# Attention kernel: a quad's PV product in single matmuls, half of it behind the last sigmoid; image writes of row 0 spread over the first stage

### Which function is being tuned?

```python
x = x + 0.5 * ffn(layernorm(x))            # ffn: three 128x128 products, then tanh
h = layernorm(x)
q, k, v = h @ Wq.T + bq, h @ Wk.T + bk, h @ Wv.T + bv     # 16 heads of 8
sim = q @ k.T / sqrt(8) / (abs(temperature) + 0.1)
scores = sum(alpha[h, f] * sin(2*pi * sim / freq[f] + phi[h, f]) for f in range(5))
w = sigmoid(scores); w = w / (w.sum(-1) + 1e-10)
x = x + layernorm(w @ v @ Wo.T + bo) * gamma + beta
x = x + 0.5 * ffn(layernorm(x))
```

### Which lines change?

In stage B a quad's second half of PV (t = 2, 3) is issued as eight single matmuls, one behind each of sets 2 to 9; the first half (t = 0, 1) of the second quad is issued in the half itself, behind its last sigmoid. The first quad's pieces each wait for one more sigmoid. Values are issued one matmul per set, projections in two halves of 256 columns, two sets apart. In stage A the layernorm of x1 moves from ScalarE (with a shift computed on GpSimd) to VectorE, SyncE's pipeline is unrolled over all rows, and the image writes of row 0 are issued at steps 10 to 14 instead of all at step 16.

```diff
-            def first_pairs(row, turn, j):
-                if isinstance(row, int) and row == B - NS:
-                    write_image(0, 0)
-                    write_image(0, 1)
+            def first_images(row, turn, j):
+                if row == IMAGES_FROM:
+                    write_queries(0, 0)
+                if row == IMAGES_FROM + 1:
+                    write_keys(0, 0)
+                if row == IMAGES_FROM + 2:
+                    write_keys(0, 1)
+                if row == IMAGES_FROM + 3:
                     sp.wait_ge(b_cst, IMAGE_CONSTS * 16)
                     sp.wait_ge(s_ones, 5)
                     load_pair(0, 0)
+                if row == IMAGES_FROM + 4:
                     load_pair(0, 1)
+                    write_image(0, 1)
+            IMAGES_FROM = 10
             pipelined(sp, (...
-                           (6, first_hT), (4, first_pairs)))
+                           (6, first_hT), (0, first_images)), peeled=B // NS)
...
-            def attend(b, q, t):
+            def attend(b, q, t, heads=range(G)):
                 bank = (BK_B, BK_A)[q % QPH]
-                if t == 0:
-                    pe.wait_ge(b_sig, b * UNITS_ROW + G * (q + 1))
-                for g in range(G):
+                for g in heads:
                     mm = nc.tensor.matmul(ps[R * g:R * (g + 1), bank, :], v_s[:, t, q * G + g, :],
                                           acc[:, (q % QPH) * G + g, L * t:L * (t + 1)],
                                           start=(t == 0), stop=(t == TC - 1))
...
-            PIECES = tuple(set_of(m * BLOCKS) for m in (2, 4, 5, 7))
+            EARLY = 2
+            PIECES_FROM = SETS
+            PIECES = [(t, g) for t in range(EARLY, TC) for g in range(G)]
...
-                        if s in PIECES and not (first and half == 0):
-                            attend(pb, pq, PIECES.index(s))
+                        if PIECES_FROM <= s < PIECES_FROM + len(PIECES) and not (first and half == 0):
+                            t, g = PIECES[s - PIECES_FROM]
+                            attend(pb, pq, t, (g,))
+                        if VALUES_FROM <= s < VALUES_FROM + TC and not end:
...
+                            values(BK_A, nh, s - VALUES_FROM)
...
                     for t in range(TC):
+                        pe.wait_ge(b_sig, b * UNITS_ROW + half * UNITS + G + t)
                         attend(b, QPH * half, t)
...
+                    pe.wait_ge(b_sig, b * UNITS_ROW + (half + 1) * UNITS)
+                    for t in range(TC if end else EARLY):
+                        attend(b, QPH * half + 1, t)
...
             pipelined(act, ((1, normalise(xn, lambda j: xin[j], 0, a_n1)),
-                            (4, normalise(hn, lambda j: x1t[j], 1, a_n2)),
...
+            def normalise_x1(row, turn, j):
+                dve.wait_ge(m_rstd[1], row + 1)
+                for t in range(TC):
+                    last = nc.vector.tensor_scalar(hn[j][:, t, :], x1t[j][:, t, :], mv[:, j, 1, t, 0:1], rstd[:, j, 1, t:t + 1],
+                                                   ALU.subtract, ALU.mult)
+                last.then_inc(a_n2, 1)
```

More of the change, by code:

```diff
@@ L254, in pipelined @@
                         work(step - lag, (step - lag) // NS, (step - lag) % NS)
[L255 to L258, removed]
+            if peeled < B // NS:
+                with eng.Fori(peeled, B // NS) as i:
+                    for j in range(NS):
+                        for lag, work in stages:
+                            work(i * NS + (j - lag), i + (j - lag) // NS, (j - lag) % NS)
             for step in range(B, B + max(lag for lag, _ in stages)):
@@ L387, in first_hT, with write_queries @@
                     sp.dma_start(hT[:, :], hT_d[0]).then_inc(b_h, 16)
-            def write_image(n, part):
+            def write_queries(n, part):
                 heads = slice(part * H // 2, (part + 1) * H // 2)
@@ L398, in write_image, with write_keys @@
                     sp.dma_start(q_d[heads, HD * at:HD * (at + 1)].rearrange("h r f l -> h r (f l)"), src).then_inc(b_img[part], 16)
+            def write_keys(part, c):
+                heads = slice(part * H // 2, (part + 1) * H // 2)
+                rows_p = slice(part * P // 2, (part + 1) * P // 2)
+                for at, n_k in ((0, 2 * c), (1, 2 * c), (2, 2 * c + 1)):
+                    sp.dma_start(k_d[heads, c, HD * at:HD * (at + 1), :],
+                                 k_sp[rows_p, n_k, :].bitcast(F32)).then_inc(b_img[part], 16)
+            def write_image(n, part):
+                write_queries(n, part)
                 for c in range(2):
-                    for at, n_k in ((0, 2 * c), (1, 2 * c), (2, 2 * c + 1)):
-                        sp.dma_start(k_d[heads, c, HD * at:HD * (at + 1), :],
-                                     k_sp[rows_p, n_k, :].bitcast(F32)).then_inc(b_img[part], 16)
+                    write_keys(part, c)
             def load_pair(n, pair):
@@ L582, in spread_tables, with transposes @@
                                  start=True, stop=True).then_inc(s_wps, 1)
-            def transposes(src, bank, ready, done):
+            def transposes(src, bank, ready, done, copied=None):
                 def work(row, turn, j):
                     pe.wait_ge(ready, row + 1)
+                    if copied and not (isinstance(row, int) and row < 2):
+                        pe.wait_ge(copied, row - 1)
                     for t in range(TC):
@@ L607, in feed_forward, with project, project_keys, project_queries @@
                 return work
[L609 to L623, removed]
+            def project(bank, n, part, done):
+                cols = slice(part * L // 2, (part + 1) * L // 2)
+                mm = nc.tensor.matmul(ps[:, bank, cols], wqk[:, n, :], hT[:, cols], start=True, stop=True)
+                if part == 1:
+                    mm.then_inc(done, 1)
+            def project_keys(b, part):
+                if part == 0:
+                    pe.wait_ge(b_h, (b + 1) * 16)
+                project(BK_B, 1, part, b_kps)
+            def project_queries(part):
+                project(BK_A, 0, part, b_qps)
+            def values(bank, half, t):
+                mm = nc.tensor.matmul(ps[:, bank, VH * t:VH * (t + 1)], hT[:, P * t:P * (t + 1)],
+                                      wvT[:, VH * half:VH * (half + 1)], start=True, stop=True)
+                if t == TC - 1:
+                    mm.then_inc(b_vps, 1)
             def first_projections(row, turn, j):
@@ L628, in first_projections @@
                     pe.wait_ge(s_tables, 1)
-                    project_keys(0)
-                    project_queries(0)
-                    values(V_FIRST, 0)
+                    for part in range(2):
+                        project_keys(0, part)
+                    for part in range(2):
+                        project_queries(part)
+                    for t in range(TC):
+                        values(V_FIRST, 0, t)
             pipelined(pe, ((2, feed_forward(A_FF, a_c1, a_ff)),
@@ L636, in _ @@
                            (1, spread_tables),
-                           (4, transposes(hn, A_TR, a_n2, a_t2)),
+                           (4, transposes(hn, A_TR, a_n2, a_t2, a_c2)),
                            (0, first_projections)), peeled=2)
@@ L665, in attend @@
                                           start=(t == 0), stop=(t == TC - 1))
-                if t == TC - 1:
-                    mm.then_inc(b_pv, 1)
-            PIECES = tuple(set_of(m * BLOCKS) for m in (2, 4, 5, 7))
-            VALUES_AT, KEYS_AT, QUERIES_AT = (set_of(m * BLOCKS) for m in (19, 27, 32))
+                    if t == TC - 1 and g == G - 1:
+                        mm.then_inc(b_pv, 1)
+            EARLY = 2
+            PIECES_FROM = SETS
+            PIECES = [(t, g) for t in range(EARLY, TC) for g in range(G)]
+            VALUES_FROM, KEYS_FROM, QUERIES_FROM = (set_of(m * BLOCKS) for m in (18, 27, 32))
             def row(b, first, last):
@@ L680, in row @@
                         angle_set(b, half, s)
-                        if s == PIECES[0]:
+                        if s == PIECES_FROM:
                             pe.wait_ge(b_v, n_half + 1)
-                            if half == 1 and not last:
-                                pe.wait_ge(b_xq, b + 2)
-                        if s in PIECES and not (first and half == 0):
-                            attend(pb, pq, PIECES.index(s))
[L688 to L698, removed]
+                        if PIECES_FROM <= s < PIECES_FROM + len(PIECES) and not (first and half == 0):
+                            t, g = PIECES[s - PIECES_FROM]
+                            attend(pb, pq, t, (g,))
+                        if VALUES_FROM <= s < VALUES_FROM + TC and not end:
+                            if s == VALUES_FROM:
+                                if first and half == 0:
+                                    pe.wait_ge(b_xq, 1)
+                                else:
```

(26 more changed lines are left out.)

### What does the profiler show before the change?

One profiled execution on the slowest core, in us unless ns is written; L12 is line 12 of the kernel. 1 busy time (PEld: TensorE's weight loads), 2 busy tenths in 40 slices (PEclk: granted clock), 3 DMA queues, 4 the chain that ended last, 5 costly groups with the idle time before them and its releaser, 6 DMA issues.

```text
span 3265.8 us, 31415 instructions
## 1 busy us (share of the span) xinstructions
PE 2207.8 (68%) x8129; PEld 1094.0 (33%) x8129; DVE 2669.8 (82%) x2158; ACT 3032.3 (93%) x2390; POOL 109.9 (3%) x153
## 2 busy tenths in 40 slices
PE   5467766666676666666676666677666666667658
PEld 4333333333333332333333333333333233333236
DVE  5298787878888787879878787888878787987767
ACT  5599999999999999999999999999999999999966
POOL 3100000000000000000000000000000000000025
PEclk8699998898999889889988988899988988998975
DMA  3535343434434343343534343443434434353233
GB/s 117 177 82 141 69 108 96 101 94 102 126 76 122 75 109 97 96 113 82 142 68 106 97 100 92 102 126 74 122 77 107 100 96 113 82 139 68 60 103 107
DMA packets 95399, 331.67 MB, mean 102 GB/s; under 512 B 24059, under 2 KB 25090, under 8 KB 72706
## 3 DMA queue, kind: packets, MB, share of 16 engines
q1 hardware_dynamic: 95362, 331.24, 40.6%
HBM read 223.42 MB, written 107.74 MB: 101 GB/s over the span
## 4 chain that ended last, share of the span: by engine, by line
ACT 57%; issue 16%; PE 13%; DVE 9%; SPq 2%; ACTq 1%; DMA 1%; POOL 0%; DVEq 0%; POOLq 0%
ACT sins L822 42%; ACT acc L829 11%; DVE acc L1032 8%; PE ps L653 8%; PE ps L663 3%; ACT L829 1%; ACT L822 1%; ACT acc L781 1%; PE ps L621 1%; SPq L401 1%; ACTq L820 1%; PE ps L589 1%; PE ps L604 0%; DVE sins L910 0%; PE ps L727 0%
## 5 line engine op out<-in xcount | busy, mean ns | idle before, releaser
L822 ACT ACTIVATE sins<-ps 128x1536 f32<-128x1536 f32 (+1 forms) x1728 | 2317.9, 1501 | 95.2 <-PE ps L653 94.4
L653 PE MATMUL ps<-qt,kt 128*128 128x512 f32 x5120 | 1683.3, 442 | 748.9 <-ACT sins L822 685.6
L1032 DVE SCALAR_TENSOR_TENSOR acc<-acc,ratio,sins 128x2048 f32<-128x2048 f32 x768 | 1748.1, 2343 | 0.0
L653 PEld LDWEIGHTS ps<-qt,kt 128*128 128x128 f32 x5120 | 867.3, 195 | 1629.3 <-ACT sins L822 1437.7
L1032 DVE SCALAR_TENSOR_TENSOR acc<-sins,ratio 128x2048 f32<-128x2048 f32 x256 | 592.7, 2346 | 380.5 <-ACT sins L822 380.4
L663 PE MATMUL ps<-acc,v_s 128*32 128x512 f32 x2048 | 345.2, 797 | 231.1 <-ACT acc L829 231.1
L829 ACT ACTIVATE acc<-acc,alpha_s 128x2048 f32<-128x2048 f32 x256 | 488.0, 1989 | 0.4
L663 PEld LDWEIGHTS ps<-acc,v_s 128*32 128x32 f32 x2048 | 62.4, 135 | 416.5 <-ACT acc L829 231.0
L1041 DVE COPY o_sb<-ps 128x512 f32<-128x512 f32 x64 | 43.8, 685 | 137.6 <-PE ps L663 137.6
L759 POOL TENSOR_TENSOR acc<-acc,gb_bc 128x512 f32<-128x512 f32 x16 | 20.7, 1295 | 3038.5 <-DMA acc<-x_scratch 3038.1
L781 ACT ACTIVATE acc<-acc,sins 128x128 f32<-128x128 f32 x192 | 77.6, 484 | 31.5 <-POOL sins L750 31.3
(11 more groups left out here) (93 smaller groups left out, 517.8 us busy)
## 6 DMA issues: line engine op xcount, KB each, us to landing
qt<-q_image SPq DMA_DIRECT2D x512, 320.0 KB, 5.8
q_image<-q_hi SPq DMA_DIRECT2D x64, 640.0 KB
kt<-k_image SPq DMA_DIRECT2D x256, 128.0 KB, 6.8
k_image<-k_sp SPq DMA_DIRECT2D x192, 128.0 KB
q_image<-q_lo SPq DMA_DIRECT2D x32, 640.0 KB
acc<-in_L_attn_x SPq DMA_DIRECT2D x16, 256.0 KB, 2.8
x_scratch<-acc SPq DMA_DIRECT2D x16, 256.0 KB, 3.0
hT_scratch<-acc SPq DMA_DIRECT2D x16, 256.0 KB, 3.2
```

What stands on the lines that cost most here:

```text
L653: mm = nc.tensor.matmul(ps[:, (s % SETS) * BANKS_SET + i, :], kt[:, slot, a, P * kb:P * (kb + 1)], qt[:, slot, f, :], start=True, stop=True)
L822: act.activation(ring[:, at:at + hi - lo, :], ps[:, bank:bank + hi - lo, :], ACT.Sin, scale=-TWO_PI_DOWN).then_inc(b_sin, 1)
L1032: ins = nc.vector.scalar_tensor_tensor(out=acc[:, unit, :], in0=before, scalar=ratio[:, h, f - 1:f], in1=sins[:, m % SINS, :], op0=ALU.mul ...
```

### What were the times without the change?

| | us |
|---|---|
| profiled execution, its own time | 3267.58 |
| its span in the trace | 3265.8 |
| ACT (ScalarE) busy | 3032.3 (93%) |
| DVE (VectorE) busy | 2669.8 (82%) |
| PE (TensorE) busy | 2207.8 (68%) |
| sines L822, busy | 2317.9, 1728 of them |
| idle of ACT ahead of a sine, released by PE L653 | 94.4 |
| PV matmuls L663, busy | 345.2, 2048 records |
| stage A, until the last copy of ACT begins | 153.4 |

### What did the forecast say?

The prediction took ScalarE to set the pace in stage B. From 3267.5 us it subtracted 47 us for stage B and 22 us for stage A, giving 3198 us, range 3165 to 3235.

### What happened to the run time?

Change in run time: +0.42%.

The changed kernel takes 3280.25 us (median of 6 runs, 3276.47 to 3285.32) against 3266.09 us before (6 runs): a ratio of 1.0042, 95% interval 1.0029 to 1.0055. It is slower by 14 us, where 3198 us was forecast.

A forecast was written before the change was run, and what follows sets the result against it.

The forecast's parts named there:

- ScalarE sets the pace and loses time only at the start of a half: Stage B: 44 sines run without wait at 1.33 us each; ScalarE waits for TensorE only at half starts, 3.0 us average.
- two pieces behind the last sigmoid keep TensorE at full clock into the next half: Stage B, end of a half: two more pieces let TensorE enter the next at full clock, removing 3.0 us of waits.
- each single costs 0.23 us, eight of them 1.5 us: Stage B sets: 1.56 us around a projection against 1.33; eight singles, less 0.3 us slack, add 1.5 us per half.
- 3.0 us per half would be saved: Stage B, start of a half: ScalarE's waits for TensorE, 94.0 us over 31 halves, would vanish.
- 47 us less: Stage B: 3.0 us saved minus 1.5 us for singles, net 1.5 us per half over 31 halves.
- spreading the image writes would gain 22 us of the 34.84 us wait in stage A: Stage A: spread writes overlap rows 10 to 15; later loads still queue behind them, so only 22 us counted as gained.
- the other side: Slower case, chance 0.04: half clock into the singles, and x loads queue behind writes so stage A wins nothing; 3298 us.

### Why was the prediction wrong?

**What set the outcome.** The eight lone PV matmuls, each of which is a visit of TensorE to PV between two sets of angle matmuls. Around them ScalarE's sines start 1.87 us apart and not 1.33, about 4.1 us lost per half of a row, and that eats all that the rest of the change gains. 2.5 of the 4.1 us come from the weights' width, 32 columns between sets of 128. With the same PV matmuls issued as two pieces of four heads the kernel took 3180.3 us, 100 us less than the changed kernel's 3280.25 and 2.7% less than the kernel before.

**That ScalarE sets the pace and loses time only at the start of a half: right.** Stage B moved as its waits there moved: they cost about 0.5 us more per half, which makes 15 us over 31 halves, and stage B took 12.9 us longer.

**That two pieces behind the last sigmoid keep TensorE at full clock into the next half: right.** The granted clock was 1.00 at 1087 to 1089 us, where it had been 0.50. With these two pieces put back into the next half TensorE was idle for 3.59 us, worked for 1 us, and the clock then read 0.53; one sine waited 1.66 us again, and the kernel took 3258.88 us, against 3180.3 with two pieces of four heads early and two late.

**That each single costs 0.23 us, eight of them 1.5 us: the step that failed.** The price was read from a projection, whose weights are 128 columns wide like those of the angle sets around it: 1.56 us from set to set. A PV matmul has 32 columns. With the eight singles made 128 columns wide (so that the kernel leaves out the attention's own product there), and nothing else changed in number or place, set and single recurred every 1.56 us and the kernel took 3202.43 us; with 32 columns it is 1.87 us. Between the two widths the trace shows no weights loaded ahead: the next set's came 0.98 us after the single had begun, and 0.43 us at equal width. That is 0.31 us per visit, both ways together. The Trainium skill, in "TensorEngine Tiling (Array Packing)", section Key Properties, states that a change of the tiling mode drains TensorE. The traces agree; their figure is the 0.31 us.

The kernel before had the right price in its own trace: a piece of four 32-wide matmuls started at 1095.09 us and the next at 1096.98, 1.89 us for set and piece.

```profile
1095.09 1.07 PE L663 MATMUL ps<-acc,v_s 128*32 128x512 f32 x8
...
1096.98 1.07 PE L663 MATMUL ps<-acc,v_s 128*32 128x512 f32 x8
```

The prediction had one matmul occupy the array as long as four heads side by side, which is right: with four heads in each of the eight visits, 32 matmuls in place of 8, the visit took 1.89 us and the kernel 3280.77 us. From that step the price of the piece of four should have followed; the projection's was taken. The Trainium skill, "TensorE: Matmul & The Clock Gate", section "Part 3: Packing small matmuls — row/col tiling", has matmuls in different tiles of the array run side by side; 0.02 us for three more agrees.

**That 3.0 us per half would be saved: right in kind, too small.** The sum of idle times leaves out the 0.12 us by which two sines overlap and which each wait between them costs on top. By that count the half at 1086 us of the kernel before had 0.40 + 2.00 + 0.26 + 0.44 + 0.26 us of idle and 5 x 0.12, 4.0 us in all, and with the average of 3.0 us idle about 3.6 per half. The singles gave all of it back, 4.1 us for 3.6: stage B took 12.9 us longer, where 47 us less were forecast. At the projection's price the sum would have come out near the time (3202.43 us measured with the wide singles, 3198 forecast), but only because two errors offset: stage B was then 65 us shorter, not 47, and stage A 2.4 us, not 22.

**That spreading the image writes would gain 22 us of the 34.84 us wait in stage A: wrong, the whole stage gained 1.9, and the spreading itself lost 4.0.** The mechanism that the prediction named for the other side is what happened. SyncE issues in order, so the writes, once ahead of a load of x, delayed that load, and VectorE waited up to 23.05 us for it. ScalarE's one wait of 34.84 us became three of 40.9 us together. With the writes put back behind the last row a wait of 35.02 us returned and the first sine started 4.0 us earlier, at 149.84 us against 153.85. So the writes took their time in the queue wherever they stood, and in the middle they held up the pipeline's head. The 5.9 us that the rest of the change gained in stage A were not in the prediction.

**What stays open.** Of the 78.6 us that the early pieces give, the part due to the clock and the part due to two visits fewer were not measured apart. By stages the difference is 84.6 us in stage B (2976.6 against 2892.0), and stage C, with the same code, took 126.8 and 132.6. The two further visits, behind sets 6 and 9, show waits of 0.43 and 0.26 us and lose 0.12 us of overlap each, 0.93 us per half or 29 us over 31 halves; the rest of stage B, some 56 us, is then the clock's, an estimate. What moves stage C by up to 6.5 us is not known.

### What carries over to other kernels?

Count the visits, not the matmuls: where 32-wide matmuls are put between 128-wide ones, each visit paid 0.31 us here for the change of width and back, and four heads in one visit cost 0.02 us more than one. Read the price of a small insertion from a row with the same weight width as well as the same columns. Work moved into a gap before a burst can be worth more than its own time, if it keeps the clock up; and transfers spread in an in-order queue should not come ahead of the loads that feed the pipeline's head.

### What did the runs show of the hardware?

- A float32 matmul of 512 columns between two fp32r sets made the cycle 1.56 us long with 128 weight columns and 1.87 us with 32, at a granted clock of 1.00.
- Eight records of four 32-wide matmuls, each of which writes its own 32 rows of a bank, took 1.06 us, two records of one 1.04 us.
- The granted clock rose from 0.50 to 1.00 while TensorE ran 32-wide PV matmuls alone. In the run without early pieces it read 1.00 through the idle stretch of 3.59 us that followed and 0.53 in the window from 1085 us on, when TensorE had been at work again for 1 us.
- An issue of a load of x on SyncE's queue took 0.34 us at 64 us, ahead of the image writes, and 0.51 us at 100 us; right behind nine image writes, at 112.72 us, it took 6.24 us, and VectorE had the row 21.4 us after the issue began.
